# Attention over sorted edges: gate matmuls two sums earlier, one-hot matrices before the first addition, fewer small VectorE instructions

**Trace summary.** The page is one execution under the profiler, slowest core; times in us unless marked ns, Lnnn a source line. Parts: engine busy times, 40 slices in busy tenths (PEclk is TensorE's granted clock), DMA queues, the critical chain, the costliest instruction groups (busy, mean ns, idle before and its releaser), DMA issues. The chain is left out here.

```text
span 8110.3 us, 163341 instructions
## 1 busy us (share of the span) xinstructions
PE 6536.1 (81%) x31398; PEld 4618.5 (57%) x31401; DVE 5813.2 (72%) x16890; ACT 4537.1 (56%) x14218; POOL 5348.2 (66%) x5301
## 2 busy tenths in 40 slices
PE   0579989889889759998898889408888888888879
PEld 0446656556556535656565556206666666666668
DVE  4577777777777767787787777777666666666633
ACT  0467777878777557787878787542222222222222
POOL 1177777777777377777777777427777777777711
PEclk9878888888888878888888888659999999999989
DMA  2556666666665545555555555555555555555533
GB/s 56 167 155 183 179 182 179 182 181 180 182 181 157 162 132 157 155 158 156 158 154 159 155 157 157 173 184 158 163 155 156 163 154 157 162 155 157 164 110 110
DMA packets 814564, 1286.17 MB, mean 159 GB/s; under 512 B 458756, under 2 KB 548664, under 8 KB 812922
## 3 DMA queue, kind: packets, MB, share of 16 engines
q0 software_dynamic: 266736, 753.44, 32.2%
q1 hardware_dynamic: 547690, 532.08, 21.7%
q10 hardware_dynamic: 80, 0.02, 0.0%
HBM read 1088.41 MB, written 249.36 MB: 165 GB/s over the span
## 5 line engine op out<-in xcount | busy, mean ns | idle before, releaser
L1204 POOL DMA_INDIRECT attend_G<-table,attend_index x3392 | 3459.4, 1020 | 1164.8 <-issue 821.5
L1345 ACT ACTIVATE attend_G<-attend_G 128x64 f32<-128x64 f32 x9984 | 2446.7, 337 | 6.8
L1253 PE MATMUL attend_psP<-attend_G,attend_hot 128*128 128x260 f32 x6656 | 2261.4, 457 | 133.0 <-DVE all_acc L1459 65.1
L1752 POOL DMA_INDIRECT messages_G<-h,messages_index x1696 | 1734.3, 1023 | 567.7 <-issue 434.3
L1253 PEld LDWEIGHTS attend_psP<-attend_G,attend_hot 128*128 128x128 f32 x6656 | 1252.0, 211 | 589.8 <-DVE all_acc L1459 235.5
L1459 DVE TENSOR_TENSOR all_acc<-all_acc,attend_psP 128x260 f32 x3120 | 1305.6, 418 | 158.2 <-PE attend_psP L1253 47.3
L1806 PE MATMUL messages_psP<-messages_G,messages_hot 128*128 128x256 f32 x3328 | 883.9, 395 | 85.0 <-DVE all_acc L1905 83.7
L1843 ACT ACTIVATE messages_gate<-messages_psG 128x512 f32<-128x512 f32 x416 | 248.4, 597 | 1086.2 <-PE messages_psG L1798 1086.2
L1798 PE MATMUL messages_psG<-messages_W,messages_hidden 128*128 128x256 f32 x3328 | 851.6, 386 | 0.0
L1905 DVE TENSOR_TENSOR all_acc<-all_acc,messages_psP 128x256 f32 x1664 | 694.6, 417 | 205.7 <-DVE messages_G L1887 85.8
L1281 PE MATMUL attend_psH<-attend_V,attend_hidden 128*128 128x256 f32 x3328 | 833.7, 380 | 0.0
(11 more groups left out here) (256 smaller groups left out, 8297.7 us busy)
## 6 DMA issues: line engine op xcount, KB each, us to landing
gates<-attend_gate SPq DMA_DIRECT2D x214, 512.0 KB, 3.2
attend_local_b<-local_row SPq DMA_DIRECT2D x212, 512.0 KB
messages_early<-gates SPq DMA_DIRECT2D x212, 512.0 KB
attend_G<-table,attend_index POOLq DMA_INDIRECT x3392
attr<-in_edge_attr_dram SPq DMA_DIRECT2D x96, 512.0 KB, 6.4
attend_rbf<-attr SPq DMA_DIRECT2D x848, 32.0 KB
messages_G<-h,messages_index POOLq DMA_INDIRECT x1696
messages_rbf<-attr SPq DMA_DIRECT2D x848, 32.0 KB
```

The lines of the kernel that those rows point to most:

```text
L1204: pool.indirect_dma_start(G[:, p, u, :], None, M.table, bass.IndirectOffsetOnAxis(index[:, p, u:u + 1], 0))\
L1253: pe.matmul(psP[:, u % BANKS, 0:ROW], hot[:, p, u, :], G[:, p, u, :], start=True, stop=True).then_inc(summed, 1)
L1345: ins = act.activation(row, row, ACT.Copy, scale=G[:, p, u, h * HW + D:h * HW + HW])
L1752: pool.indirect_dma_start(G[:, p, u, :], None, M.h3, bass.IndirectOffsetOnAxis(index[:, p, u:u + 1], 0))\
```

**Starting point.**

- median of 3 runs: 8126.38 us (8107.14 to 8137.39)
- profiled execution, and its span: 8112.04 us, 8110.3 us
- PE, DVE, ACT, POOL busy, share of the span: 81%, 72%, 56%, 66%
- mean granted TensorE clock: 0.890
- L1204 POOL gathers x3392: 3459.4 us, 1020 ns each
- L1253 PE sums (two matmul records each) x6656: 2261.4 us, 457 ns each
- L1459 DVE additions x3120: 1305.6 us, 418 ns each
- L1455 DVE first addition, four to a visit, x832: 178.5 us, idle before them 313.3 us

**Computes.**

```python
feat = (h @ W).reshape(N, H, D)                # H = 4 heads, D = 64
el = jnp.sum(feat * al, axis=-1)
er = jnp.sum(feat * ar, axis=-1)
e = jax.nn.leaky_relu(el[src] + er[dst], 0.2)
emax = jax.ops.segment_max(e, dst, num_segments=N)
ex = jnp.exp(e - emax[dst])
denom = jax.ops.segment_sum(ex, dst, num_segments=N)
rst = jax.ops.segment_sum(feat[src] * (ex / denom[dst])[:, :, None], dst, num_segments=N)
...
gate = jax.nn.sigmoid(jax.nn.silu(rbf @ W1 + b1) @ W2 + b2)   # of the message layer
aggr = jax.ops.segment_sum(gate * h[src], dst, num_segments=N)
```

**Patch.** The first gate matmuls (`gate_first`) stand behind sum 6 and not sum 8, and the copy that feeds them behind addition 4 and not 5. The first step of VectorE's `prepare` (the one-hot matrices `hotT` and `through`) runs ahead of the visit's first addition and not behind it. The table `goes_on` is replaced by two tables made once, `joint` (already scaled) and `taken`. The two products into `ends` become one over adjoining maxima; the carry scan writes into `around`; the shrink is no longer scaled after the exponential, as `joint` is added to its exponent. With that step gone the last step of `prepare`, `keep`, stands behind addition 12 and not 14. TensorE's `after = {5, 6, 7, 9, 11, 15}` stays.

```diff
-                if u == 8:
+                if u == 6:
                     gate_first(i)
...
-                link.run(dve.tensor_scalar(through[:, 0, :], goes_on[:, p, 1:U + 1], -1.0, BIG, ALU.add, ALU.mult))
-                dve.tensor_tensor(through[:, 1, :], through[:, 0, :], alike[:, p, :], ALU.add)
+                dve.tensor_tensor(through[:, :], joint[:, p, 1:U + 1], alike[:, p, :], ALU.add)
...
-                dve.tensor_scalar(ends[:, 0, :], K.visit_of[:, :], run[:, P - 1:P], None, ALU.mult)
-                dve.tensor_scalar(ends[:, 1, :], K.visit_of[:, :], top[:, 0:1], None, ALU.mult).then_inc(ends_up, 1)
+                dve.tensor_tensor(ends[:, :, :], K.visit_of[:, :].unsqueeze(1).broadcast_to([R, 2, U]),
+                                  maxima[:, P - 1:P + 1].unsqueeze(2).broadcast_to([R, 2, U]), ALU.mult).then_inc(ends_up, 1)
...
-                link.run(dve.tensor_copy(last[:, :], carry[:, U:U + 1]))
-                dve.tensor_copy(carry[:, 0:1], last[:, :])
-                dve.tensor_tensor_scan(carry[:, 1:U + 1], whole[:, p, :], ends_p[:, 0:U], last[:, 0:1], ALU.add, ALU.max)
...
-                dve.tensor_copy(around[:, 0, :], carry[:, 0:U])
-                dve.tensor_tensor(around[:, 1, :], through[:, 0, :], back[:, 1:U + 1], ALU.add).then_inc(around_up, 1)
+                last = around[:, 1 - p, 0, U:U + 1]
+                dve.tensor_copy(around[:, p, 0, 0:1], last)
+                dve.tensor_tensor_scan(around[:, p, 0, 1:U + 1], whole[:, p, :], ends_p[:, 0:U], last, ALU.add, ALU.max)
...
+                dve.tensor_tensor(around[:, p, 1, 0:U], joint[:, p, 1:U + 1], back[:, 1:U + 1], ALU.add).then_inc(around_up, 1)
...
-                dve.tensor_scalar(old[:, 2, :], old[:, 2, :], 0.0, None, ALU.min)
+                dve.tensor_scalar(old[:, 2, :], old[:, 2, :], 0.0, joint[0:1, p, 0:1], ALU.min, ALU.add)
+                dve.tensor_copy(shrink[:, H:2 * H], taken[:, p, :])
                 dve.tensor_tensor(diff[:, :], low2[:, :], high2[:, :], ALU.subtract).then_inc(diff_up, 1)
-                yield
-
-                dve.wait_ge(shrink_up, i + 1)
-                dve.tensor_copy(shrink[:, H:2 * H], goes_on[0:1, p, 0:1].broadcast_to([1, H]))
-                dve.tensor_scalar(shrink[:, 0:H], shrink[:, 0:H], goes_on[0:1, p, 0:1], None, ALU.mult).then_inc(shrunk_up, 1)
                 yield
...
-            after, hot_after = {0, 4, 5, 6, 8, 10, 12, 14}, {1, 2, 3, 13}
+            after, hot_after = {4, 5, 6, 8, 10, 12, 14}, {1, 2, 3, 13}
...
+                    next(steps)
                     for u in range(U):
                         add(i, p, u)
-                        if u == 5:
+                        if u == 4:
                             gate_copy(i)
```

More of the change, by code:

```diff
@@ L434, in visit_tables @@
         alike = sb("alike", [P, NC])
+        taken = sb("taken", [P, NC, H])
+        joint = sb("joint", [P, NC])
         local_t = sb("local_t", [P, V])
@@ L475, in _ @@
             sp.dma_start(by_visit(M.whole), whole[:, :].unsqueeze(2), allow_slow_non_contiguous=True).then_inc(stored, 16)
-            sp.dma_start(by_visit(M.goes_on), same0[:, :].unsqueeze(2), allow_slow_non_contiguous=True).then_inc(stored, 16)
-            sp.wait_ge(stored, 32 + (8 + H) * 16)
+            sp.dma_start(by_visit(M.joint), joint[:, :].unsqueeze(2), allow_slow_non_contiguous=True).then_inc(stored, 16)
+            sp.dma_start(M.taken.rearrange("(c p) h -> p c h", p=P), taken[:, :, :]).then_inc(stored, 16)
+            sp.wait_ge(stored, 32 + (9 + H) * 16)
         @block.tensor
@@ L563, in _ @@
             link.run(dve.tensor_copy(same0[:, :], same[:, :, 0]))
+            dve.tensor_scalar(taken[:, :, :], same0[:, :].unsqueeze(2).broadcast_to([P, NC, H]), 1.0, None, ALU.mult)
+            dve.tensor_scalar(joint[:, :], same0[:, :], -1.0, BIG, ALU.add, ALU.mult)
             link.run(dve.tensor_scalar(same[:, :, :], same[:, :, :], -1.0, BIG, ALU.add, ALU.mult))
@@ L1011, in attend @@
     NI = S.NI
-    TABLES = 6
+    TABLES = 7
     with ExitStack() as ctx:
@@ L1023, in attend @@
         alike = sb("alike", [H, 2, U])
-        goes_on = sb("goes_on", [H, 2, U + 1])
+        joint = sb("joint", [H, 2, U + 1])
+        taken = sb("taken", [1, 2, H])
         lists = sb("lists", [2, S.V], I32)
@@ L1027, in attend @@
         er = sb("er", [P, R])
-        run = sb("run", [R, P])
-        top = sb("top", [R, P])
+        maxima = sb("maxima", [R, 2 * P])
+        run, top = maxima[:, 0:P], maxima[:, P:2 * P]
         ends = sb("ends", [R, 2, U])
-        last = sb("last", [H, 1])
-        carry = sb("carry", [H, U + 1])
         back = sb("back", [H, U + 1])
-        around = sb("around", [H, 2, U])
-        through = sb("through", [H, 2, U])
+        around = sb("around", [H, 2, 2, U + 1])
+        through = sb("through", [H, U])
         spread = sb("spread", [R, 2, U])
@@ L1057, in attend @@
         (tiles_up, hotT_up, hot_up, el_turned, er_up, ends_up, ends_in, around_up, start_in, top_up, top_turned,
-         diff_up, weights_up, shrink_up, shrunk_up, keep_in, keep_up, weighed, summed, added, linked) = (sem(n) for n in (
+         diff_up, weights_up, shrink_up, keep_in, keep_up, weighed, summed, added, linked) = (sem(n) for n in (
              "tiles_up", "hotT_up", "hot_up", "el_turned", "er_up", "ends_up", "ends_in", "around_up", "start_in",
-             "top_up", "top_turned", "diff_up", "weights_up", "shrink_up", "shrunk_up", "keep_in", "keep_up", "weighed",
+             "top_up", "top_turned", "diff_up", "weights_up", "shrink_up", "keep_in", "keep_up", "weighed",
              "summed", "added", "dve_linked"))
@@ L1109, in tables @@
                 sp.dma_start(apart[:, p, 0:P], M.apart[bass.ds(v * H, R), :]).then_inc(tables_up[p], 16)
-                for out, table, w in ((whole, M.whole, U), (alike, M.alike, U), (goes_on, M.goes_on, U + 1)):
+                for out, table, w in ((whole, M.whole, U), (alike, M.alike, U), (joint, M.joint, U + 1)):
                     line = table[bass.ds(v, w)].rearrange("(o n) -> o n", o=1)
                     sp.dma_start(out[:, p, :], line.broadcast_to([H, w])).then_inc(tables_up[p], 16)
+                sp.dma_start(taken[:, p, :], M.taken[bass.ds(v, 1), :]).then_inc(tables_up[p], 16)
             def attributes(i, p):
@@ L1160, in turn @@
                 sources(i + 2, p)
-                sp.wait_ge(shrunk_up, i + 1)
+                sp.wait_ge(keep_in, i + 1)
                 sp.wait_ge(hot_up, 4 * i + 4)
@@ L1236, in prepare @@
                 hold(pe, around_up, i + 1, passed_pe)
-                pe.matmul(start_p, K.rows_of[:, :], around[:, :, :], start=True, stop=True).then_inc(start_in, 1)
+                pe.matmul(start_p, K.rows_of[:, :], around[:, p, :, 0:U], start=True, stop=True).then_inc(start_in, 1)
                 yield
@@ L1242, in prepare @@
                 yield
-                hold(pe, shrunk_up, i + 1, passed_pe)
+                hold(pe, shrink_up, i + 1, passed_pe)
                 pe.matmul(keep_p, K.ones[:, :], shrink[:, :], start=True, stop=True).then_inc(keep_in, 1)
@@ L1357, in _ @@
             regs = [dve.alloc_register(f"dve{layer}_tile{u}") for u in range(U)]
-            LINKS = 16
+            LINKS = 14
             def one_hot(p, j):
@@ L1383, in prepare @@
                 link.run(dve.tensor_tensor_scan(top[:, ::-1], apart[:, p, P:0:-1], run[:, ::-1], -BIG, ALU.add, ALU.max))
-                dve.tensor_scalar(ends[:, 0, :], K.visit_of[:, :], run[:, P - 1:P], None, ALU.mult)
-                dve.tensor_scalar(ends[:, 1, :], K.visit_of[:, :], top[:, 0:1], None, ALU.mult).then_inc(ends_up, 1)
+                dve.tensor_tensor(ends[:, :, :], K.visit_of[:, :].unsqueeze(1).broadcast_to([R, 2, U]),
+                                  maxima[:, P - 1:P + 1].unsqueeze(2).broadcast_to([R, 2, U]), ALU.mult).then_inc(ends_up, 1)
                 yield
                 dve.wait_ge(ends_in, i + 1)
-                link.run(dve.tensor_copy(last[:, :], carry[:, U:U + 1]))
-                dve.tensor_copy(carry[:, 0:1], last[:, :])
-                dve.tensor_tensor_scan(carry[:, 1:U + 1], whole[:, p, :], ends_p[:, 0:U], last[:, 0:1], ALU.add, ALU.max)
-                link.run(dve.tensor_tensor_scan(back[:, U - 1::-1], through[:, 1, ::-1], ends_p[:, 2 * U - 1:U - 1:-1], -BIG, ALU.add, ALU.max))
-                dve.tensor_copy(around[:, 0, :], carry[:, 0:U])
-                dve.tensor_tensor(around[:, 1, :], through[:, 0, :], back[:, 1:U + 1], ALU.add).then_inc(around_up, 1)
+                last = around[:, 1 - p, 0, U:U + 1]
+                dve.tensor_copy(around[:, p, 0, 0:1], last)
+                dve.tensor_tensor_scan(around[:, p, 0, 1:U + 1], whole[:, p, :], ends_p[:, 0:U], last, ALU.add, ALU.max)
+                link.run(dve.tensor_tensor_scan(back[:, U - 1::-1], through[:, ::-1], ends_p[:, 2 * U - 1:U - 1:-1], -BIG, ALU.add, ALU.max))
```

(6 more changed lines are left out.)

**After the run.** Change in run time: +5.9%.

The changed kernel takes 8611.93 us (median of 3 runs, 8586.17 to 8612.93) against 8126.38 us before: ratio 1.0591, 95% interval 1.0547 to 1.0635. It is 486 us slower, or 2.33 us in each of the 208 visits. The forecast was 8032 us.

A forecast was written before the change was run, and what follows sets the result against it. No engine was taken as the bound alone: VectorE, TensorE and GpSimd's gathers form a ring. Half of the removed VectorE work, 0.45 us a visit or 94 us, gave 8126 - 94 = 8032 us, range 7890 to 8180.

The forecast's parts named there:

- the work goes round in a ring: In the attention visit, VectorE, TensorE and GpSimd's gathers hand work round; none bounds the 22.86 us alone.
- TensorE runs half of a visit at the low clock: In the visit read, TensorE runs half the ring at low clock, PE busy all 4.70 us of one stretch at 0.50.
- half of the removed work, 0.45 us a visit: Small VectorE work of 906 ns a visit goes away; half counted, 94 us over 208 visits.
- The keep step: Behind addition 12, VectorE waits about 2 us for TensorE's multiply behind sum 15, pushing later work back; no cost counted.
- the time that was free before the next visit: VectorE's wait ahead of a visit's first addition, 1.5 us each, taken as room for pushed additions and one-hot quarter.
- The one-hot step ahead of the first addition: One-hot matrices move into VectorE's 1.5 us wait before the first addition; gain capped near 312 us, not all counted.
- The strongest way to the other side: TensorE's gate matmuls wait for the attributes' copy, delaying ends, carries, next weights: net 0.5 us a visit, about 8230 us; slower 0.25.

The follow-up runs named there:

- the fewer instructions alone: The changed kernel with gate matmuls, keep step and one-hot step all put back to their old places: 8120.03 us, ratio 0.9989 against the kernel before.

**Why the prediction was wrong.**

The forecast was 8032 us, 94 us faster, with 7890 to 8180 as the range. The kernel took 8611.93 us, 486 us slower.

**The main cause** is the new place of two steps, and the larger part is that of VectorE's keep step, which moved from behind addition 14 to behind addition 12 while its matmul on TensorE stayed behind sum 15. With the keep step alone put back the changed kernel took 8227.01 us, so 385 of the 486 us go with it; with the first gate matmuls alone put back it took 8362.33 us, 250 us less. The two overlap, as 385 + 250 is more than 486. Counted up from the kernel that has neither (8076.77 us), the keep step costs 286 us, the gate matmuls 150 us, both together 535 us. With both and the one-hot step put back it took 8120.03 us, so the rest of the change costs nothing. How the two places act is read from the traces: VectorE and TensorE wait for each other in turn, and TensorE's idle time grows from 2.08 to 4.14 us a visit.

**That no engine is the bound alone, and that the work goes round in a ring: right.** The changed kernel has 142.7 us less of VectorE's work, and every engine waits longer: GpSimd for sums 339.5 us in a stretch of 2000 us where it waited 125.2 us before. That TensorE runs half of a visit at the low clock was read from a long visit, though: it took 22.86 us at a mean granted clock of 0.78, the next one 20.83 us at 0.92, and over 1000 us the mean visit is 21.39 us at 0.88. With the two levels of 0.50 and 1.00 that is an estimated 0.44 of the visit read, and 0.24 of the mean one.

**"I take half of the removed work, 0.45 us a visit": mis-sized.** The mean times of the removed instructions add up to about 0.9 us a visit, but these small instructions overlap with their neighbours in the timeline: VectorE's busy time fell by 0.65 us a visit (5813.2 to 5678.1 us in the whole kernel). That was worth 0.06: the fewer instructions alone gave 8120.03 against 8132.65 us, ratio 0.9989 (0.9979 to 0.9999). Much of it became longer waits of VectorE for TensorE: in 2000 us, 106.6 us where it was 81.2 for the ends matmul, and 52.8 where it was 41.3 for the carries that TensorE spreads. The share was a guess; the rows of before already showed VectorE waiting on TensorE within the same steps.

**The keep step: seen, and priced at nothing. This is the step that failed.** The prediction said that VectorE would wait about 2 us there and push three additions and a one-hot quarter "into the time that was free before the next visit". It waits 2.86 us. But that time, put at 1.5 us a visit, was mostly not free. A load of 16 registers stands there, which takes VectorE 1.10 us a visit (the median in either kernel) and which the profile doesn't count as busy. In the changed kernel the one-hot step stands behind that load, and 96.4 us over 84 visits are idle ahead of it, 1.15 us a visit, though the step needs no sum: of the 1.5 us at most about 0.4 could take work. Before, the same gap was put down to TensorE's sum, since that is the semaphore of the next counted instruction. So the pushed work, the load and the one-hot step all stood ahead of the first addition, and TensorE, with its four banks full, waited for it 1.44 us a visit; with the keep step put back it waited 21.7 / 84 = 0.26 us. The step that was put at nothing costs 286 us beside the old place of the gate matmuls and 385 us beside the new one.

**The one-hot step ahead of the first addition: right in direction, but not for a free wait.** Beside the fewer instructions it gave 43 us (8120.03 to 8076.77 us), though the gap stayed. A likely reason, which no run separates, is that 0.75 us of work left the way between the first addition and the next three. Beside the other two places it gave nothing that can be told (8622.72 us without it, 8611.93 with it).

**The strongest way to the other side was the right mechanism with too small a price, and like the keep step it stood outside the sum.** It had the gate matmuls wait for their copy and delay the ends and the next weights by 0.5 us a visit more than is saved, for 8230 us. In the changed kernel TensorE waits 32.0 / 83 = 0.39 us a visit for that copy, VectorE's wait for the ends is 2.15 us (0.98 before), and the scans come late enough for TensorE to wait 1.39 us a visit for the second of them (34.0 us in the same 2000 us before, 0.4 us a visit). With this move and the keep step at its old place the kernel took 8227.01 us; that the figure is so near 8230 is partly luck, as the move itself costs 150 us there and not 104. What the sentence lacked is that a second delay in the same ring would come on top.

**TensorE's clock changed what the idle time cost.** With the gate matmuls sooner but the keep step at its old place, TensorE is idle 3.85 us a visit against 2.03 without the gate matmuls' move, and yet the visit is only 0.68 us longer, for its busy time falls from 19.34 to 18.19 us: the granted clock is 0.91 against 0.86, and the first gate matmuls take 443 ns against 647. Add the keep step, and idle time grows by only 0.29 us, to 4.14, while busy time is back at 19.63 us and the clock at 0.83. So 1.44 of the 1.73 us a visit that the keep step costs there show as slower matmuls and not as a wait. With the gate matmuls at their old place it is the other way: of the 1.02 us a visit that the keep step costs there (in an execution 64 us above that kernel's median), 0.72 are idle time. In one visit of the changed kernel (2010 to 2034 us) TensorE was busy 2.09 us of the 4.34 us up to the end of its wait for the second scan, at a granted 1.00; behind that wait four of the second gate matmuls took 1.92 us at a granted 0.50, the lower of the two levels, and four of the same later in the visit 1.03 us at 1.00. The Trainium skill, "TensorE: Matmul & The Clock Gate", Part 1, says that the gate sets the clock by how busy the engine has recently been; the trace agrees as far as the low clock came behind the half-idle stretch. Which of the gaps in a visit brings the low clock was not taken apart.

**Still open.** With the keep matmul moved up behind sum 13, VectorE no longer waited for it and the kernel still took 8620.92 us, as TensorE then waited for the exponential and its second gate matmuls took 507 ns each, up from 432. TensorE's wait for the first addition had gone too, and its idle time was the same, 4.16 us a visit. So neither wait as such is the whole price of the keep step's place; how much of it is the wait and how much the order behind it was not told apart.

**What to carry to other kernels.**

When a step that waits on another engine moves up in an in-order queue, look up where its producer stands in the other queue: here the consumer went from addition 14 to 12 and its matmul stayed behind sum 15, which cost 286 to 385 us. Removing small instructions from an engine that already waited within the same chain bought almost nothing here (0.65 us a visit of its busy time removed, 0.06 gained), and when a step is removed from a list that hands out places by order, each later step moves to a place that nobody chose. An idle time labelled with a semaphore isn't proof that the engine was free for it: look for register loads ahead of the waiting instruction, which have rows of their own (1.10 us here), and compare the gap's length from turn to turn.

**What was not expected of the hardware.**

- Loading 16 registers from SBUF takes VectorE a median of 1.10 us (1093 to 1136 ns over 208 visits of the changed kernel), and the gap around it is the same in every kernel that has the one-hot step behind it: between 95.1 and 96.5 us in the same 2000 us, 0.94 and 1.36 us in turns as the load begins during the last addition or behind it.
- More idle time went with less busy time of TensorE for the same matmuls: 18.19 us a visit at a clock of 0.91 with 3.85 us idle, 19.34 us at 0.86 with 2.03 us idle.
- One product over two broadcast halves (64x32) took 185 ns, where the two products that it replaces took 260 and 221 ns for 64x16 each.
